# First routing of a mixture-of-experts kernel: coded token lists summed in one PSUM bank, vector work moved to GpSimd, constant products added on TensorE

### What does this kernel compute?

```python
def _L0_ffn_ref(x, gate_w, w1, w2):        # x: (8, 1024, 256), 16 experts, top 2
    logits = xf @ gate_w.T
    probs = jax.nn.sigmoid(logits)
    top_vals, sel = jax.lax.top_k(probs, K)
    weights = top_vals / (top_vals.sum(-1, keepdims=True) + 1e-06)
    onehot = jax.nn.one_hot(sel.reshape(-1), E, dtype=jnp.int32)
    ranks = jnp.take_along_axis(jnp.cumsum(onehot, axis=0), flat_sel[:, None], axis=1)[:, 0] - 1
    valid = ranks < capacity               # capacity 1280
    slot = jnp.where(valid, flat_sel * capacity + ranks, sentinel)
    ...                                    # rows to slots, two matmuls per expert, gathered back
x = x + 0.5 * _L0_ffn_ref(_layernorm(x, axis=-1), L0_ffn_gate_w, L0_ffn_w1, L0_ffn_w2)
x = x + _L0_attn_ref(_layernorm(x, axis=-1), L0_attn_W_qkv, L0_attn_b_qkv)
x = x + 0.5 * _L0_ffn_ref(_layernorm(x, axis=-1), L0_ffn_gate_w, L0_ffn_w1, L0_ffn_w2)
```

### What does the change do?

The row one-hots of chunk c now carry the factor 2**c, and the tile one-hots a token code (token number in the chunk plus a constant), so that all eight chunks' products are summed in one PSUM bank and the code is read from the bits of the float at the end: the exponent gives the chunk and the mantissa the token. The four operations a chunk on the running list go, and so does the list of scatter indices. GpSimd makes the per-expert counts and the carry, and the first pick's row one-hots of every second tile in all chunks but the last. On TensorE the third transpose group and the second logits follow the rank products, where they stood ahead of them; and products of constants, 512 columns wide, into a bank that nobody reads, are put ahead of the first gate (14), inside it (4), and between the list products of the tiles (7 a chunk).

```diff
@@ -53,6 +53,9 @@
 EPS = 1e-5
 SCALE = 1.0 / 16.0
 MASKED = -1e30
+CODE_SHIFT = 13
+CODE_BASE = SEQ * (127 + 10)
+POOL_ROWS = 12
 BANK = 512
 NSLOT = E * CAP
 PICKS = TOPK * TPC
@@ -106,6 +109,12 @@
         sp.dma_start(self.bv[:], self.bqkv[2 * D:3 * D].partition_broadcast(P)).then_inc(self.at_w_in, 16)
+def keep_busy(pe, s, bank):
+
+    pe.matmul(s.psum[:, bank * BANK:(bank + 1) * BANK].rearrange("p (k q) -> p k q", q=P), s.ones_bf[:],
+              s.ones_bf[:].unsqueeze(1).to_broadcast([P, BANK // P, P]), start=True, stop=True)
+
+
 def setup_constants(nc, ctx, s, gate_wT):
     def sb(name, shape, dt):
...
@@ -187,13 +194,12 @@
...
             dve.tensor_copy(s.token[:], token_i[:])
-            dve.memset(s.chunk_at[:], 0.0)
+            dve.tensor_scalar(s.token_code[:], token_i[:], float(SEQ - 1), None, ALU.add)
...
@@ -534,6 +541,8 @@
             self.oh[:].rearrange("p k j e -> p (k j) e"),
             s.iota_e[:].unsqueeze(1).to_broadcast([P, TOPK * self.n, E]),
             self.idf[:].rearrange("p k j -> p (k j)").unsqueeze(2).to_broadcast([P, TOPK * self.n, E]), ALU.is_equal))
+        if self.picks:
+            after(dve, self.summing, c * 3)
         dve.tensor_tensor(self.chosen[:], self.oh[:, 0], self.oh[:, 1], ALU.add).then_inc(self.chosen_ok, 1)
         assert self.links == self.CHOSEN
@@ -596,16 +605,24 @@
             last = dve.tensor_tensor(self.rk[:, k], self.oh[:, k], counts, ALU.mult)
         last.then_inc(self.read[5], 1)
         dve.wait_ge(self.read[5], c + 1)
+        if self.picks:
+            self.dve_pick_slot(dve, c, link)
+            return
         with self.nc.allow_low_precision("counts up to TPC per partition, exact in bfloat16"):
             dve.tensor_reduce(self.taken[:], self.chosen[:].rearrange("p j e -> p e j"), AX.X, ALU.add)
         link(dve.tensor_reduce(self.rank[:].rearrange("p k j -> p (k j)"),
                                self.rk[:].rearrange("p k j e -> p (k j) e"), AX.X, ALU.add))
         dve.tensor_tensor(s.carry[:], s.carry[:], self.taken[:], ALU.add).then_inc(self.carried, 1)
         dve.tensor_scalar(self.over[:], self.rank[:], float(CAP), 1000.0, ALU.is_ge, ALU.mult)
-        if not self.picks:
-            link(dve.scalar_tensor_tensor(self.at_slot[:], self.idf[:], float(CAP), self.rank[:], ALU.mult, ALU.add))
-            link(dve.scalar_tensor_tensor(self.at_slot[:], self.over[:], 1000.0, self.at_slot[:], ALU.mult, ALU.add))
-            return
+        link(dve.scalar_tensor_tensor(self.at_slot[:], self.idf[:], float(CAP), self.rank[:], ALU.mult, ALU.add))
+        link(dve.scalar_tensor_tensor(self.at_slot[:], self.over[:], 1000.0, self.at_slot[:], ALU.mult, ALU.add))
+
+    def dve_pick_slot(self, dve, c, link):
+
+        s = self.s
+        link(dve.tensor_reduce(self.rank[:].rearrange("p k j -> p (k j)"),
+                               self.rk[:].rearrange("p k j e -> p (k j) e"), AX.X, ALU.add))
+        dve.tensor_scalar(self.over[:], self.rank[:], float(CAP), 1000.0, ALU.is_ge, ALU.mult)
         link(dve.scalar_tensor_tensor(self.at_slot[:], self.idf[:], float(CAP), self.rank[:], ALU.mult, ALU.add))
         link(dve.scalar_tensor_tensor(self.at_slot[:], self.over[:], 1000.0, self.at_slot[:], ALU.mult, ALU.add))
         slot = s.pick_slot[:, bass.ds(c * PICKS, PICKS)].rearrange("p (k j) -> p k j", k=TOPK)
@@ -624,18 +641,21 @@
                                self.s.lost[:, 0:TOPK * self.n], ALU.min))
         assert self.links == self.CHAIN
-    def dve_onehots(self, dve, c, tiles=range(TPC)):
-
+    def rows_on_pool(self, c, j):
+
+        return [0, 1] if c < CHUNKS - 1 and j % 2 else [1]
+
+    def dve_onehots(self, dve, c):
         s = self.s
-        if 0 in tiles:
-            after(dve, self.listed, c)
-        for j in tiles:
-            dve.tensor_scalar(self.onehot_row[:, j, 0, :], s.iota_tile[:, 0:P], self.lowf[:, 0, j:j + 1],
-                              None, ALU.is_equal)
+        after(dve, self.listed, c)
+        for j in range(TPC):
+            if 0 not in self.rows_on_pool(c, j):
+                dve.tensor_scalar(self.onehot_row[:, j, 0, :], s.iota_tile[:, 0:P], self.lowf[:, 0, j:j + 1],
+                                  float(2 ** c), ALU.is_equal, ALU.mult)
             for k in range(TOPK):
                 dve.tensor_scalar(self.onehot_tile[:, j, k, :], s.iota_tile[:], self.tilef[:, k, j:j + 1],
-                                  s.token[:, j:j + 1], ALU.is_equal, ALU.mult).then_inc(self.onehots, 1)
+                                  s.token_code[:, j:j + 1], ALU.is_equal, ALU.mult).then_inc(self.onehots, 1)
     def pool_onehots(self, pool, c):
@@ -643,68 +663,67 @@
         after(pool, self.listed, c)
         stand_alone(pool, self.s)
         for j in range(TPC):
-            pool.tensor_scalar(self.onehot_row[:, j, 1, :], self.s.iota_tile[:, 0:P],
-                               self.lowf[:, 1, j:j + 1], None, ALU.is_equal).then_inc(self.row_onehots, 1)
+            for k in self.rows_on_pool(c, j):
+                pool.tensor_scalar(self.onehot_row[:, j, k, :], self.s.iota_tile[:, 0:P], self.lowf[:, k, j:j + 1],
+                                   float(2 ** c), ALU.is_equal, ALU.mult).then_inc(self.row_onehots, 1)
+
+    def pool_partial(self, pool, c):
+
+        pool.wait_ge(self.chosen_ok, c + 1)
+        stand_alone(pool, self.s)
+        pool.tensor_tensor(self.partial[:], self.chosen[:, 0:HALF], self.chosen[:, HALF:TPC],
+                           ALU.add).then_inc(self.summing, 1)
+        pool.wait_ge(self.summing, c * 3 + 1)
+        pool.tensor_tensor(self.partial[:, 0:2], self.partial[:, 0:2], self.partial[:, 2:4],
+                           ALU.add).then_inc(self.summing, 1)
+        pool.wait_ge(self.summing, c * 3 + 2)
+        pool.tensor_tensor(self.taken[:], self.partial[:, 0], self.partial[:, 1], ALU.add).then_inc(self.summing, 1)
+
+    def pool_carry(self, pool, c):
+
+        pool.wait_ge(self.summing, c * 3 + 3)
+        pool.wait_ge(self.ranked, c + 1)
+        stand_alone(pool, self.s)
+        pool.tensor_tensor(self.s.carry[:], self.s.carry[:], self.taken[:], ALU.add).then_inc(self.carried, 1)
     def pe_list(self, pe, c):
-        self.wait_bank(pe, 6, c)
-        n = TPC * TOPK
-        for i in range(n):
-            j, k = i // TOPK, i % TOPK
-            pe.wait_ge(self.onehots, c * n + i + 1)
-            if k == 1:
-                pe.wait_ge(self.row_onehots, c * TPC + j + 1)
-            last = pe.matmul(self.bank(6, c)[:, 0:NST], self.onehot_row[:, j, k, :], self.onehot_tile[:, j, k, :],
-                             start=(i == 0), stop=(i == n - 1))
+        for j in range(TPC):
+            for k in range(TOPK):
+                pe.wait_ge(self.onehots, (c * TPC + j) * TOPK + k + 1)
+                if k in self.rows_on_pool(c, j):
+                    before = sum(len(self.rows_on_pool(c, i)) for i in range(j))
+                    pe.wait_ge(self.row_onehots, c * POOL_ROWS + before + self.rows_on_pool(c, j).index(k) + 1)
+                last = pe.matmul(self.bank(6, c)[:, 0:NST], self.onehot_row[:, j, k, :], self.onehot_tile[:, j, k, :],
+                                 start=(c == j == k == 0), stop=(c == CHUNKS - 1 and j == TPC - 1 and k == TOPK - 1),
+                                 skip_group_check=True)
+            if j < TPC - 1:
+                keep_busy(pe, self.s, 7)
         last.then_inc(self.listed, 1)
     def pe_count(self, pe):
         last = CHUNKS - 1 if self.picks else CHUNKS
         pe.wait_ge(self.carried, last + 1)
+        pe.wait_ge(self.read[5], last + 1)
         pe.matmul(self.bank(5, last)[:, BANK - E:BANK], self.s.ones_bf[:], self.s.carry[:], start=True,
                   stop=True).then_inc(self.counted, 1)
-    def dve_list(self, dve, c):
-
-        s = self.s
-        dve.wait_ge(self.listed, c + 1)
-        found = self.bank(6, c)[:, 0:NST]
-        dve.tensor_scalar(self.taken_slot[:], found, 1.0, s.chunk_at[:, 0:1], ALU.min, ALU.mult)
-        dve.tensor_tensor(s.slots[:], found, s.slots[:], ALU.add).then_inc(self.read[6], 1)
-        dve.wait_ge(self.read[6], c + 1)
-        dve.tensor_scalar(s.chunk_at[:], s.chunk_at[:], float(SEQ), None, ALU.add)
-        dve.tensor_tensor(s.slots[:], s.slots[:], self.taken_slot[:], ALU.add).then_inc(self.added, 1)
-        dve.wait_ge(self.added, c + 1)
-
     def dve_counted(self, dve):
         dve.wait_ge(self.counted, 1)
         dve.tensor_copy(self.s.chosen_by[:], self.bank(5, CHUNKS - 1 if self.picks else CHUNKS)[:, BANK - E:BANK])
-    def dve_finish(self, dve, scratch):
+    def dve_finish(self, dve):
         s = self.s
-        tok, gat, emp = scratch
-        base = CHUNKS * self.CHAIN
-        n = 0
-
-        def link(ins):
-            nonlocal n
-            n += 1
-            ins.then_inc(self.chain, 1)
-            dve.wait_ge(self.chain, base + n)
-
         self.dve_counted(dve)
-        dve.tensor_scalar(gat[:], s.slots[:], -1.0, 0.0, ALU.add, ALU.max)
```

(47 more changed lines are left out.)

### What does the profiler show before the change?

How to read it: one execution, slowest core, us unless ns; L and a number is a source line. 1 busy time by engine, 2 the same in 40 slices (tenths; PEclk the granted TensorE clock), 3 DMA queues, 4 the chain that set the end, 5 groups by cost and what they waited for, 6 DMA issues and landing times. The chain is left out here.

```text
span 1581.5 us, 28786 instructions
## 1 busy us (share of the span) xinstructions
PE 1431.2 (90%) x9501; PEld 1297.7 (82%) x9502; DVE 1068.9 (68%) x2788; ACT 710.4 (45%) x1445; POOL 808.6 (51%) x810
## 2 busy tenths in 40 slices
PE   5995899999999991999999999987399999999996
PEld 4773789899999891788998999976389899989995
DVE  4988567667667754768778787846275666777763
ACT  4651344434344431455555654642144444554443
POOL 2544733334344406243566666645445665676665
PEclk9985799999999995999999999999599999999998
DMA  5530557547665644343444545422456766777854
GB/s 184 165 115 27 169 182 226 180 131 243 199 196 169 223 165 136 112 146 117 140 145 157 152 154 162 140 87 87 168 111 116 163 126 120 167 147 159 168 92 54
DMA packets 186175, 233.31 MB, mean 148 GB/s; under 512 B 15328, under 2 KB 164320, under 8 KB 186080
## 3 DMA queue, kind: packets, MB, share of 16 engines
q1 hardware_dynamic: 143072, 154.44, 30.7%
q0 software_dynamic: 43008, 77.63, 22.7%
HBM read 121.00 MB, written 111.02 MB: 147 GB/s over the span
## 5 line engine op out<-in xcount | busy, mean ns | idle before, releaser
L1060 POOL DMA_INDIRECT out<-m_yo,m_xg x160 | 268.2, 1676 | 179.9 <-ACT m_yo L1256 103.7
L1194 PE MATMUL psum<-m_w2h,m_hh 128*128 128x256 f32 x1092 | 310.9, 285 | 0.0
L1194 PE MATMUL psum<-m_w2l,m_hh 128*128 128x256 f32 x1092 | 309.0, 283 | 0.0
L1194 PE MATMUL psum<-m_w2h,m_hl 128*128 128x256 f32 x1092 | 308.9, 283 | 0.0
L1050 POOL DMA_INDIRECT m_xg<-rows,m_gidx x160 | 164.6, 1029 | 223.6 <-ACT m_yo L1251 182.3
L1243 ACT ACTIVATE m_h<-psum 128x512 f32<-128x512 f32 x320 | 189.8, 602 | 196.8 <-PE psum L1166 196.2
L1276 DVE TENSOR_TENSOR m_xl<-psum,m_xh 128x512 fp32r<-128x512 f32 x160 | 104.6, 686 | 198.5 <-ACT m_xh L1232 197.9
L1290 DVE TENSOR_TENSOR m_hl<-m_h,m_hh 128x512 fp32r<-128x512 f32 x320 | 221.9, 693 | 11.0
L1194 PEld LDWEIGHTS psum<-m_w2l,m_hh 128*128 128x128 f32 x1092 | 209.4, 192 | 1.7
L1194 PEld LDWEIGHTS psum<-m_w2h,m_hh 128*128 128x128 f32 x1092 | 209.2, 192 | 1.7
L1194 PEld LDWEIGHTS psum<-m_w2h,m_hl 128*128 128x128 f32 x1092 | 209.2, 192 | 0.0
(11 more groups left out here) (256 smaller groups left out, 3065.1 us busy)
## 6 DMA issues: line engine op xcount, KB each, us to landing
rows<-m_empty SPq DMA_DIRECT2D x16, 1440.0 KB, 9.0
m_xg<-rows SPq DMA_DIRECT2D x80, 288.0 KB, 3.2
y<-m_yo SPq DMA_DIRECT2D x80, 256.0 KB, 2.4
raw<-w SPq DMA_DIRECT2D x32, 512.0 KB, 5.5
m_raw<-w SPq DMA_DIRECT2D x32, 512.0 KB, 5.7
r_xc<-x SPq DMA_DIRECT2D x16, 512.0 KB, 6.8
rows<-r_xn SPq DMA_DIRECT2D x8, 1024.0 KB, 5.3
xa<-x SPq DMA_DIRECT2D x16, 512.0 KB, 5.4
```

The source lines that it names most:

```text
L1060: pool.indirect_dma_start(stream[:, :], bass.IndirectOffsetOnAxis(xg[j % NXG][:, t, TOKEN:TOKEN + 1].bitcast(U32), axis=0), yo[b][:, t, :] ...
L1194: last = pe.matmul(out, a[p][:, f, at + t * P:at + (t + 1) * P], b[w][:, f, :], start=(n == 0), stop=(n == 3 * FC - 1))
```

### How long did it take before?

| what | value |
|---|---|
| device time | 1582.96 us, median of 3 (1582.61 to 1582.96) |
| profiled execution | 1583.61 us, span 1581.5 us |
| busy over the span | TensorE 90%, VectorE 68%, ScalarE 45%, GpSimd 51% |
| VectorE busy, 60 to 70, 70 to 80, 80 to 90 us | 8.49, 9.58, 8.75 us of 10 |
| TensorE busy, the same stretches | 9.56, 8.60, 9.37 us of 10 |
| GpSimd busy, the same stretches | 2.59, 5.34, 6.43 us of 10 |
| granted TensorE clock, 0 to 100, 100 to 105, 105 to 170 us | 1.00, 0.80, 0.50 |
| granted TensorE clock, 190 to 260 us | 1.00 |

### What happened to the run time?

New time over old: 1.0038, so close to no change.

The changed kernel took 1587.81 us (median of 10 runs, 1585.67 to 1592.76) against 1582.74 us for the kernel before in the same comparison: a ratio of 1.0038, 95% interval 1.0029 to 1.0046. It is slower by 5 us, where 21 us less were forecast. The profiled execution has a span of 1586.3 us, 4.8 us more than before.

The account below looks back on a forecast made before the run. VectorE was taken to bound each full chunk; 2.4 us in seven chunks (17 us), 2 us at the end and 1.5 us from the clock made 21 us less: 1562 us, 8 times in 10 between 1553 and 1578.

Parts of the forecast that it names:

- the step that failed: Full chunk of the first routing: VectorE bounds it, repeating every 15.66 us with only 0.81 us of waiting.
- 3.0 us a chunk: VectorE, first routing: list operations 1.07, carry 0.4, half the row one-hots 0.7, wait 0.81 us; together up to 3.0 us.
- the 1.07 us for the list: VectorE, each chunk: taking off the four list operations (60.80 to 61.87 us) gains 1.07 us.
- give back perhaps 0.7 us: GpSimd, each chunk: twelve row one-hots at 0.63 us take 7.6 us; later list products lose perhaps 0.7 us.
- The new order on TensorE: TensorE, each chunk: rank products come sooner, removing VectorE's 0.81 us wait behind two transposes and logits.
- TensorE worked as at 1.2 GHz: TensorE, first 100 us: transposes take 256 ns against 150 ns in the second routing, despite a granted clock of 1.00.
- seven a chunk would hold the clock: TensorE, first routing: fourteen constant products before the first gate raise the clock, seven a chunk hold it; 1.6 us at 2.4 GHz.
- The rival that the prediction named: TensorE stays at 1.2 GHz, 3.3 us more a chunk, bound at about 16.7 us: 1588 us; slower had chance 0.08.
- The end of the routing: End of the first routing: the last list and final operations shrink to two, gaining 2 us.
- 1.5 us from a fuller clock: Start of the expert phase: a fuller TensorE clock gains 1.5 us.
- 2.4: First routing: the summed gain in each of seven chunks is 2.4 us, 17 us in all.

### Why was the prediction wrong?

The main cause of the measured 5 us is the move of the first pick's row one-hots of every second tile from VectorE to GpSimd. With that part alone put back, the changed kernel took 1567.89 us: 20 us less than as it was changed, and 14 us less than before the change. With that part alone added to the kernel before, it took 1595.88 us against 1581.7. The rest of the change is a gain of about 14 us, and this one move takes 20 us from it. The factor 2**c on GpSimd's row one-hots costs nearly as much: without it, and with all twelve still on GpSimd, the changed kernel took 1571.73 us, 16 us less. The two act on the same step of each chunk, so 20 and 16 us do not add up.

**What bounds a chunk: the step that failed.** The prediction called VectorE the bound, since it waited only 0.81 us a chunk (it was 85% to 96% busy), and counted every operation taken off it as time gained, 3.0 us a chunk. It let GpSimd's longer work take only 0.7 us of that. But a chunk is a loop: GpSimd makes the row one-hots, TensorE's list products end with them, then TensorE makes the transposes and logits that stand ahead of the next rank products, then VectorE makes the next slots, and with these GpSimd starts again. GpSimd's eight row one-hots lay in that loop before the change, 5.11 us of a chunk of 15.6. They ended at 59.82 us, 0.16 us behind VectorE's last one-hot, and so close an end hid which of the two TensorE waited for. VectorE's list operations were not in the loop: the chosen experts were ready at about 64.8 us and TensorE came to the rank products at 66.66 us. So the trace gives no worth to the 1.07 us for the list by itself; no run took those operations away alone.

**GpSimd's twelve row one-hots.** The prediction had them at 7.6 us and let them "give back perhaps 0.7 us". They took 8.9 to 10.2 us where eight had taken 5.1 us, 3.8 to 5.1 us a chunk more. Even at the price that the prediction had, the move was a loss: twelve with the compare alone took 7.36 us in the kernel before, and the kernel was 14 us slower. The factor 2**c, which the prediction left out of the price, makes each of them a compare and a multiply, 0.76 us instead of 0.63 us.

**A second path that took over.** From the end of one chunk's row one-hots to the start of the next it took 10.50 us before and 8.00 us after. The path over the slots would have allowed 7.2 us, but GpSimd's own order did not: ahead of the row one-hots stand its normalization operations, which wait for ScalarE's squares, and these for the first two transpose groups behind the list products. That path starts at the end of GpSimd's row one-hots too, took 8.0 us in the middle chunks, and was hidden before by the longer path over the slots. It isn't the new order of TensorE that made it late: with the old order put back the normalization started 5.00 us behind the end of the row one-hots, as in the changed kernel.

**The new order on TensorE.** The prediction took it for 0.8 us a chunk. It was worth more: the work ahead of the rank products fell from 6.57 to 3.65 us, 2.9 us less. Of these about 1.7 us a chunk came through in the middle chunks, since then the second path was the longer one (8.00 us to the next row one-hots, against 9.68 with the old order). With the old order put back the changed kernel took 1600.06 us, 12 us more.

**The clock.** That TensorE worked as at 1.2 GHz throughout the first routing of the kernel before was right. Four transposes took 1.06 us there while the profile granted 1.00, and as much where it granted 0.50. The Trainium skill, in "TensorE: Matmul & The Clock Gate" (Part 1, What's actually happening), states that the throttled state is the default and that activity releases it. The trace agrees: behind the fourteen constant products and 7.6 us without work the first eight transposes still took 2.00 us, as before, and behind the next four constant products the transposes took 0.60 us for four, where the same group took 1.06 us in the kernel before. The forecast that seven a chunk would hold the clock was wrong in part: in windows of 20 us the granted clock was 0.57 to 0.74 between 30 and 150 us of the changed kernel. It was 0.68, 1.00, 0.83, 0.91 and 0.87 from 30 to 130 us where the row one-hots had gone back to VectorE, and 0.50, 0.76, 0.58, 0.67 and 0.59 there without the constants. The rival that the prediction named, constants at 1.2 GHz that make TensorE the bound, gave almost the measured time (1588 us) for the wrong reason: without any of them the changed kernel took 1590.01 us, 2 us more.

**The end of the routing.** Two operations instead of the last list and the final ones were a gain: from the last slots to the first use of the list by GpSimd it took 7.8 us instead of 9.1 (153.07 to 160.91, against 145.23 to 154.34). The prediction had 2 us. Its 1.5 us from a fuller clock as the expert phase starts came only in part: in the 20 us behind the first use of the list the granted clock was 0.60 and 0.72 against 0.50 and 0.66 before, and the fourth copy of list indices followed the first by 52.4 us instead of 53.0. The prediction's own terms also add up to 2.3 us a chunk (3.0 less 0.7) and not 2.4, which changes nothing here. The loop's loss came to 9.4 us over the seven chunk distances in those traces (115.95 us against 106.54); 1.6 us of it came back at the start and 1.3 us here, so the expert phase got its list 6.6 us later. That is more than the 4.8 us between the spans; 0.65 us of the difference is that shorter start of the expert phase, and the other 1.1 us were not followed through the later phases.

Left open: why GpSimd's twelve took 10.0 to 10.2 us in three middle chunks and 8.9 to 9.0 us in the others. It was the third to fifth chunk in each kernel that had the factor, with eight row one-hots too (6.8 to 7.0 us against 5.6 to 6.3), and no chunk without the factor. No run here took VectorE's work beside them away. Nor was the rest of the change taken apart: what the counts and the carry on GpSimd and the one list at the end are worth each, no run shows.

### What carries over to other kernels?

An engine that is 90% busy in a stage need not be its bound. Follow the loop from one chunk's result to the next chunk's same result over all engines, and add up its steps in each engine's order: work is only gained where it lies on that loop, and work moved off the busiest engine onto one that is often idle can cost most of its length there if the loop goes through that engine (here 2.25 us more on GpSimd made a chunk 1.8 us longer). Then look for the second-longest path, since it caps what shortening the first one gives. Before moving an operation, ask for its price on the new engine with all that the change adds to it, and what stands ahead of it in that engine's order.

### What did the runs show of the hardware?

A compare of 128x128 f16 on GpSimd took 0.63 us and the same with a multiply as second operation 0.76 us (means up to 175 us). On VectorE the compare alone took 0.28 us in the kernel before (mean of 64) and the one with both 0.25 us in the changed kernel with its row one-hots back on VectorE (mean of 64), each overlapped to about 0.17 us from start to start. In these runs the second operation cost nothing on VectorE and 0.13 us on GpSimd. The Trainium skill's "GPSIMD Engine Reference" (Key points) states that GpSimd shares its SBUF interfaces with VectorE and that some forms of VectorE's instructions contend with it. The traces show GpSimd's groups of twelve varying between 8.9 and 10.2 us, but no run here tells whether that is the cause.

Where the clock's record shows 1.00 from the start of an execution it need not be the rate: the transposes of the kernel before took 256 ns each in its first 140 us (recorded mean 0.87) and 150 ns between 800 and 1000 us (1.00). In the kernel before TensorE had work in its pipeline for 8.6 to 9.6 us of every 10 between 60 and 90 us and still ran at the 1.2 GHz rate; with seven constant products a chunk and the row one-hots on VectorE it ran much of that stage at the 2.4 GHz rate, and the kernel took 1567.89 us against 1576.61 without them. In the profiled executions 4.9 us of that lay in the routing. The constants are not the only way to a higher clock: without them, and with the row one-hots on VectorE and TensorE's new order, single groups of transposes ran at the faster rate too (eight in 1.07 us at 118.16 us, where they took 1.94 us in most chunks).
